# Product-key FFN: transposes that add up four heads in place of scaled diagonals, and two of eight outer products on GpSimd

### What is the reference?

```python
x = x + _L0_ffn_ref(_layernorm(x), Wq, keys, down_embed, up_embed, Wg, Wu, Wd)

def _L0_ffn_ref(hidden_states, Wq, keys, down_embed, up_embed, Wg, Wu, Wd):
    ...
    sim = jnp.einsum('pbthn,hkpn->pbthk', q, keys)
    sx, ix = jax.lax.top_k(sim[0], TOPK)
    sy, iy = jax.lax.top_k(sim[1], TOPK)
    all_scores = (sx[..., :, None] + sy[..., None, :]).reshape(b, t, HEADS, TOPK * TOPK)
    all_indices = (ix[..., :, None] * NUM_KEYS + iy[..., None, :]).reshape(b, t, HEADS, TOPK * TOPK)
    scores, pk = jax.lax.top_k(all_scores, TOPK)
    indices = jnp.take_along_axis(all_indices, pk, axis=-1)
    down = down_embed[indices]
    up = up_embed[indices]
    w = jnp.einsum('btd,bthkd->bthk', hidden_states, down)
    w = jax.nn.silu(w) * jax.nn.softmax(scores, axis=-1)
    experts_states = jnp.einsum('bthk,bthkd->btd', w, up)
    mlp = jax.nn.silu(hidden_states @ Wg.T) * (hidden_states @ Wu.T) @ Wd.T
    return mlp + experts_states
```

### Which lines change?

The eight outer products of a tile are made by ScalarE (six) and GpSimd (two, the last head of each half), none by VectorE. The row exponentials and the threshold are scaled by the inverse softmax sum beforehand (`rows`, `bar`), so each head's product has its final weight; VectorE thresholds each, into `kept` for ScalarE's and in place for GpSimd's. TensorE then transposes the four heads' chunks and adds them up in the same bank (64 transposes a tile). The diagonals, the ratios and the joining of heads are gone. ScalarE's Silus are spread between its products, the feeds of TensorE between its other steps, the similarities have banks of their own, and the loops are unrolled. The diff, cut to its core:

```diff
+        BY_ACT = [(0, 0), (0, 1), (0, 2), (1, 0), (1, 1), (1, 2)]
+        BY_POOL = [(0, 3), (1, 3)]
+        BY_DVE = []
...
-        STREAMS = 3
...
-        prod = m.sb("prod", [P, 2, SIM_HEADS, HALF])
-        kept = m.sb("kept", [P, 2, STREAMS, HALF])
+        bar, rows = m.sb("bar", [P, 2, SIM_HEADS]), m.sb("rows", [P, 2, SIM_HEADS, ROWS])
+        prod = m.sb("prod", [P, len(UNITS), HALF])
+        kept = m.sb("kept", [P, len(BY_ACT), HALF])
...
-        feed_bank = [m.bank(f"feed{i}") for i in range(3)]
-        weight_bank = [[m.bank(f"weight{h}{i}") for i in range(2)] for h in range(2)]
+        sim_bank, feed_bank, out_bank = [m.bank(f"sim{i}") for i in range(2)], [m.bank(f"feed{i}") for i in range(2)], m.bank("out")
+        WEIGHTS = 3
+        weight_bank = [m.bank(f"weight{i}") for i in range(WEIGHTS)]
+        def made(unit):
+            return prod[:, UNITS.index(unit), :]
+        def thresholded(unit):
+            return kept[:, BY_ACT.index(unit), :] if unit in BY_ACT else made(unit)
...
         def _(pe):
-                streams = STREAMS - joined(k, half)
-                for c in range(4 * bank, 4 * bank + 4):
-                    for s in range(streams):
-                        last = nc.tensor.matmul(weight_bank[half][c // 4][:, P * (c % 4):P * (c % 4) + P], kept[:, half, s, P * c:P * c + P],
-                                                diag[:, k % 2, s, :], start=(s == 0), stop=(s == streams - 1))
+            def weigh(n, half, part):
+                turn = 4 * n + 2 * half + part
+                if part == 0:
+                    pe.wait_ge(picked_ready, n * len(UNITS) + SIM_HEADS * (half + 1))
+                elif half == 1:
+                    pe.wait_ge(clipped_ready, n + 1)
+                if turn >= WEIGHTS:
+                    pe.wait_ge(mixed_ready, turn - WEIGHTS + 1)
+                for c in range(4):
+                    for h in range(SIM_HEADS):
+                        at = P * (4 * part + c)
+                        last = nc.tensor.matmul(weight_bank[turn % WEIGHTS][:, P * c:P * c + P], thresholded((half, h))[:, at:at + P],
+                                                ident[:, :], is_transpose=True, start=(h == 0), stop=(h == SIM_HEADS - 1))
+                last.then_inc(weight_ready, 1)
...
+            for n in range(TILES):
+                even, pair = n % 2 == 0, (n + 1) // 2
+                ahead = not even and n + 1 < TILES
+                weigh(n, 0, 0)
+                if even:
+                    feed(pair, SILUS)
                 if ahead:
+                    feed(pair, 0)
+                weigh(n, 0, 1)
+                if even:
+                    feed(pair, SILUS + 1)
+                if ahead:
+                    feed(pair, 1)
+                    feed(pair, 2)
+                if n + 2 < TILES:
+                    sims(n + 2)
+                if ahead:
+                    feed(pair, 3)
+                if n:
+                    mix_out(n - 1, 1)
+                if ahead:
+                    feed(pair, 4)
+                    feed(pair, 5)
+                weigh(n, 1, 0)
+                if ahead:
+                    feed(pair, 6)
+                    feed(pair, 7)
+                weigh(n, 1, 1)
+                if ahead:
+                    feed(pair, 8)
+                    feed(pair, 9)
+                mix_out(n, 0)
+            mix_out(TILES - 1, 1)
...
         def _(act):
-            def fetch(q, k):
-                n = q * T + k
-                if k >= 2:
-                    act.wait_ge(sims_ready, n - 1)
-                nc.scalar.activation(tokens[:, k % 2, :], xnT[:, bass.ds(n * P, P)], ACT.Copy).then_inc(tokens_ready, 1)
...
-            def products(q, k):
-                n = q * T + k
-                act.wait_ge(ex_ready, n + 1)
-                for half in range(2):
-                    for h in range(MADE[half]):
-                        act.wait_ge(prod_used, n * UNITS + (MADE[0] * half + (1, 3, 2, 4)[h]))
-                        for a in range(HALF_ROWS):
-                            row = X + ROWS * h + HALF_ROWS * half + a
-                            last = nc.scalar.activation(prod[:, half, h, SUBKEYS * a:SUBKEYS * a + SUBKEYS],
-                                                        ex[:, k % 2, Y + SUBKEYS * h:Y + SUBKEYS * h + SUBKEYS], ACT.Copy,
-                                                        scale=ex[:, k % 2, row:row + 1])
-                        last.then_inc(prod_ready, 1)
+            def product(n, unit):
+                half, h = unit
+                act.wait_ge(rows_ready, n + 1)
+                if n:
+                    act.wait_ge(picked_ready, count(UNITS, n - 1, unit))
+                for a in range(HALF_ROWS):
+                    last = nc.scalar.activation(made(unit)[:, SUBKEYS * a:SUBKEYS * a + SUBKEYS], ex[:, n % 2, Y + SUBKEYS * h:Y + SUBKEYS * h + SUBKEYS],
+                                                ACT.Copy, scale=rows[:, n % 2, h, HALF_ROWS * half + a:HALF_ROWS * half + a + 1])
+                last.then_inc(act_made, 1)
...
+            def spread(pair, before, units):
+                total = before + units if pair else units
+                start = before if pair else 0
+                return [range(SILUS * (start + j) // total, SILUS * (start + j + 1) // total) for j in range(units)]
+            exponentials(0)
+            for n in range(TILES):
+                silus = spread(n // 2, len(second), len(first))
+                for j, unit in enumerate(first):
+                    product(n, unit)
+                    if n % 2 == 0:
+                        for step in silus[j]:
+                            silu(n // 2, step)
+                if n + 1 < TILES:
+                    exponentials(n + 1)
+                silus = [range(SILUS * j // (len(first) + len(second)), SILUS * (j + 1) // (len(first) + len(second))) for j in range(len(second))]
+                for j, unit in enumerate(second):
+                    product(n, unit)
+                    if n % 2 and n + 1 < TILES:
+                        for step in silus[j]:
+                            silu((n + 1) // 2, step)
...
         def _(pool):
-            def diagonals(q, k):
+            for n in range(TILES):
+                for unit in BY_POOL:
+                    half, h = unit
+                    pool.wait_ge(rows_ready, n + 1)
+                    if n:
+                        pool.wait_ge(weight_ready, 4 * (n - 1) + 2 * half + 2)
+                    to, shape, at = outer(unit)
+                    nc.gpsimd.tensor_tensor(to, rows[:, n % 2, h, at].unsqueeze(2).broadcast_to(shape),
+                                            ex[:, n % 2, Y + SUBKEYS * h:Y + SUBKEYS * h + SUBKEYS].unsqueeze(1).broadcast_to(shape),
+                                            ALU.mult).then_inc(pool_made, 1)
...
         def _(dve):
+            def select(n):
...
-                nc.vector.tensor_scalar(bar[:, :], picked[:, :, TOPK - 1], 1.0 - 2.0 ** -22, None, ALU.mult)
-                tt(ratio[:, :], inverse[:, 1:4:2], total[:, 0:3:2], ALU.mult).then_inc(selected, 1)
+                nc.vector.scalar_tensor_tensor(bar[:, n % 2, :], picked[:, :, TOPK - 1], 1.0 - 2.0 ** -21, inverse[:, :], op0=ALU.mult, op1=ALU.mult)
+                tt(rows[:, n % 2, :, :], ex[:, n % 2, X:TOPS].rearrange("p (h a) -> p h a", a=ROWS),
+                   inverse[:, :].unsqueeze(2).broadcast_to([P, SIM_HEADS, ROWS]), ALU.mult).then_inc(rows_ready, 1)
...
-                both = kept[:, half, 0, :]
-                threshold(both, 0).then_inc(prod_used, 1)
-                threshold(prod[:, half, 1, :], 1).then_inc(keep_chain, 1)
-                threshold(kept[:, half, 1, :], 2).then_inc(prod_used, 1)
-                if joined(k, half):
-                    threshold(prod[:, half, 3, :], 3).then_inc(keep_chain, 1)
-                dve.wait_ge(keep_chain, linked + 1)
-                dve.wait_ge(prod_used, used + 1)
-                nc.vector.scalar_tensor_tensor(both, prod[:, half, 1, :], ratio[:, 0:1], both, op0=ALU.mult, op1=ALU.add).then_inc(prod_used, 1)
-                if own:
-                    dve.wait_ge(own_ready, n * len(OWN) + (OWN.index(half) + 1))
-                if joined(k, half):
-                    dve.wait_ge(keep_chain, linked + 2)
-                    dve.wait_ge(prod_used, used + 2)
-                    second = kept[:, half, 1, :]
-                    last = nc.vector.scalar_tensor_tensor(second, prod[:, half, 3, :], ratio[:, 1:2], second, op0=ALU.mult, op1=ALU.add)
-                else:
-                    last = threshold(kept[:, half, 2, :], 3)
-                if not own:
-                    last.then_inc(prod_used, 1)
...
+            def keep_picked(n, half):
                 if half == 0:
+                    dve.wait_ge(rows_ready, n + 1)
+                if n:
+                    dve.wait_ge(weight_ready, 4 * (n - 1) + 2 * half + 2)
+                for unit in BY_DVE:
```

(165 more changed lines are left out.)

186 lines of the change are left out of this document (25 added, 161 removed).

### What does the profiler show before the change?

The page is one execution under the profiler, slowest core; times in us unless marked ns, Lnnn a source line. Parts: engine busy times, 40 slices in busy tenths (PEclk is TensorE's granted clock), DMA queues, the critical chain, the costliest instruction groups (busy, mean ns, idle before and its releaser), DMA issues. The chain is left out here.

```text
span 1085.5 us, 17348 instructions
## 1 busy us (share of the span) xinstructions
PE 946.1 (87%) x5400; PEld 782.6 (72%) x5400; DVE 849.8 (78%) x1802; ACT 692.0 (64%) x1956; POOL 191.3 (18%) x172
## 2 busy tenths in 40 slices
PE   7888878588989889898977888873999999999997
PEld 5566666477989789888976466662877777777776
DVE  5576762769999999999996676647788888888887
ACT  4776637989898898989870866532444444444444
POOL 0133300100001100110120233300221222212220
PEclk9999999789999999999998999976999999999999
DMA  7000000000000000000000000000000000000001
GB/s 242 1 1 1 2 20 1 1 1 1 1 2 1 0 0 1 0 0 1 1 2 1 0 2 1 1 23 0 20 24 16 22 22 17 23 18 22 22 14 39
DMA packets 10665, 15.29 MB, mean 14 GB/s; under 512 B 2032, under 2 KB 8816, under 8 KB 10224
## 3 DMA queue, kind: packets, MB, share of 16 engines
q1 hardware_dynamic: 10320, 13.95, 4.3%
q10 hardware_dynamic: 288, 0.68, 0.2%
HBM read 13.58 MB, written 1.05 MB: 13 GB/s over the span
## 5 line engine op out<-in xcount | busy, mean ns | idle before, releaser
L809 ACT ACTIVATE f0t_prod<-f0t_ex 128x128 f32<-128x128 f32 x896 | 264.3, 389 | 0.9 <-DVE f0t_kept L944 0.7
L722 PE MATMUL f0t_weight<-f0t_diag,f0t_kept 128*128 128x128 f32 x1408 | 180.4, 292 | 40.9 <-DVE f0t_carrier L960 39.2
L722 PEld LDWEIGHTS f0t_weight<-f0t_diag,f0t_kept 128*128 128x128 f32 x1408 | 176.7, 208 | 44.3 <-issue 23.5
L1306 ACT ACTIVATE f1e_gate<-f1e_g 128x512 f32<-128x512 f32 x132 | 79.1, 599 | 171.9 <-PE f1e_g L1227 171.9
L1351 DVE TENSOR_TENSOR f1e_gu<-f1e_gate,f1e_u 128x512 f32<-128x512 f32 x132 | 90.8, 688 | 50.0 <-PE f1e_u L1227 29.0
L926 DVE SCALAR_TENSOR_TENSOR f0t_kept<-f0t_prod,f0t_bar 128x1024 f32<-128x1024 f32 x88 | 116.8, 1328 | 0.6
L1362 DVE TENSOR_TENSOR f1e_hid_lo<-f1e_hid,f1e_hid_hi 128x512 fp32r<-128x512 f32 x132 | 97.9, 741 | 0.1
L1358 DVE TENSOR_TENSOR f1e_hid<-f1e_gu,f1e_c 128x512 f32<-128x512 f32 x128 | 88.0, 687 | 8.4
L1313 ACT ACTIVATE f1e_hid_hi<-f1e_hid 128x512 fp32r<-128x512 f32 x132 | 82.3, 623 | 1.1 <-DVE f1e_hid L1358 1.1
L843 POOL TENSOR_TENSOR f0t_diag<-main_ident,f0t_inverse 128x128 f32<-128x128 f32 x16 | 14.3, 893 | 372.3 <-DVE f0t_ratio L909 372.3
L231 ACT ACTIVATE a1t_exps<-a1t_scores,a1t_neg_top 128x77 f32<-128x77 f32 x256 | 56.9, 404 | 31.6 <-DVE a1t_neg_top L253 31.6
(11 more groups left out here) (224 smaller groups left out, 2029.6 us busy)
## 6 DMA issues: line engine op xcount, KB each, us to landing
f1e_raw<-in_pairs SPq DMA_DIRECT2D x32, 192.0 KB, 2.4
main_x<-in_x SPq DMA_DIRECT2D x1, 1024.0 KB, 10.0
early_downT<-in_downT SPq DMA_DIRECT2D x1, 1024.0 KB, 8.5
early_up<-in_up SPq DMA_DIRECT2D x1, 1024.0 KB, 10.6
out_x<-main_x SPq DMA_DIRECT2D x4, 256.0 KB, 2.8
a0s_wk<-in_Wk SPq DMA_DIRECT2D x1, 512.0 KB, 4.2
a0s_wv<-in_Wv ACTq DMA_DIRECT2D x1, 512.0 KB, 5.2
a0s_wqT<-in_WqT SPq DMA_DIRECT2D x2, 256.0 KB, 6.8
```

What stands on the lines that cost most here:

```text
L722: last = nc.tensor.matmul(weight_bank[half][c // 4][:, P * (c % 4):P * (c % 4) + P], kept[:, half, s, P * c:P * c + P], diag[:, k % 2, s, ...
L809: last = nc.scalar.activation(prod[:, half, h, SUBKEYS * a:SUBKEYS * a + SUBKEYS], ex[:, k % 2, Y + SUBKEYS * h:Y + SUBKEYS * h + SUBKEYS] ...
L1306: nc.scalar.activation(gate[:, n % 2, :], g_bank[:, :], ACT.Silu).then_inc(silu_ready, 1)
```

### What were the times without the change?

| | |
|---|---|
| median of 3 runs | 1092.03 us (1088.67 to 1092.63) |
| the profiled execution | 1087.31 us, span 1085.5 us |
| TensorE matmul busy over the span | 946.1 us (87%) |
| VectorE busy | 849.8 us (78%) |
| ScalarE busy | 692.0 us (64%) |
| GpSimd busy | 191.3 us (18%) |
| stage of the change, steady part (264 to 552 us), of each 48 us | TensorE 44.3, VectorE 45.3, ScalarE 43.0, GpSimd 3.9 to 5.8 |

### Did it help?

Slower: a run takes 0.62% more time than it did.

| | before | after |
|---|---|---|
| median (lowest to highest), 10 runs each | 1090.03 us (1087.08 to 1092.63) | 1096.41 us (1093.6 to 1099.42) |
| profiled execution | 1087.31 us, span 1085.5 us | 1099.42 us, span 1097.6 us |

The ratio is 1.0062, with a 95% interval of 1.0044 to 1.0079: the change made the kernel slower by 0.6%.

What follows compares the result with a forecast made beforehand. ScalarE and VectorE together were to bound the stage at about 22 us a tile instead of 24.0; 2 us times 16 tiles, minus a slower start, gave 28 us less: 1064 us, 8 times in 10 between 1046 and 1094.

Steps and rivals of the forecast that it cites:

- The sums of work: Busy time per tile of the stage after the change: VectorE about 20.8 us, TensorE 19.3, ScalarE 18.8.
- transposes are one record each and run at the pace of a matmul record: TensorE in the stage: 64 transposes replace 88 matmul records at 0.118 us each, saving 2.8 us a tile.
- about 3 us of waits a tile on top of ScalarE's work: ScalarE's Silus wait for feeds issued after the first half's thresholds: about 3 us a tile added, partly inherited by VectorE.
- The cost of GpSimd: Two 1024-column GpSimd products a tile take some 13 us of GpSimd and cost VectorE about 3.1 us.
- The way to the other side that I named: GpSimd's long products slow VectorE by 6 us a tile, not 3: 24.6 us a tile, 1102 us; chance of slower 0.16.

### Why was the prediction wrong?

**Outcome.** I forecast 1064 us, 28 us less; the measured median is 1096.41 us, 6.4 us more than before (ratio 1.0062, 1.0044 to 1.0079), outside of the range of 1046 to 1094.

**Main cause.** VectorE set the pace before (45.3 of 48 us busy, 47.9 us for a pair of tiles). The change takes work from VectorE, ScalarE and TensorE, but orders it so that each waits for the next in turn: thresholds, then transposes and the feeds that TensorE issues behind them, then Silus and products, then thresholds. One turn of that ring takes 51.3 us for two tiles, while VectorE is busy some 40 us of it. Three things lengthen it, and their gains overlap. The largest effect had GpSimd: with its two products cut to a slice of 16 columns, all waits kept, the kernel took 1061.35 us, 35 us less. With the first two feeds of each pair issued ahead of the transposes and nothing else moved it took 1075.19 us, 21 us less; with both 1051.48 us. With the same two products made in full by VectorE it took 1086.34 us, 10 us less (ratio to before 0.9949, 0.9931 to 0.9967), and with matmuls added only to keep TensorE's clock up 1087.63 us, 9 us less (0.9971, 0.9953 to 0.9989). Each of these takes the kernel below the time before, so no one of them alone can be called what made it slower. Moving work that lies off the ring did nothing: with five of ScalarE's Silus put behind its products it took 1097.38 us.

**The sums of work were right.** I reckoned 20.8 us a tile for VectorE, 19.3 for TensorE and 18.8 for ScalarE. The windows give about 20.0, 20.7 and 18.3 (busy share times 25.7 us a tile). TensorE's excess fits its clock, which fell from 0.96 to 0.89. That transposes are one record each and run at the pace of a matmul record held: sixteen in 1.75 us, 0.109 us each at full clock, against 0.118.

**The step that failed: about 3 us of waits a tile on top of ScalarE's work, so 22 us a tile.** A tile took 25.7 us, and ScalarE's idle time is 25.7 - 18.3 = 7.4 us of it; VectorE's is 5.7. I had seen that ScalarE's Silus wait for feeds behind thresholds, but I added a wait to one engine's sum and did not follow the chain all the way round. The trace of the kernel after shows the loop: VectorE (22 us), TensorE (20) and ScalarE (9) in a pair of tiles, 51.3 us, which is the period. Moving the two feeds that stand on it gave 21 us, a part of which is the clock's. The wait that stood out most, 8.2 us of ScalarE for its first feed, was not to be mended from ScalarE's side: with the Silus moved behind the products VectorE's waits of 3.4 and 1.6 us ahead of them went, others of 2.2 and 1.4 us came a tile later, and the time was that of the kernel after.

**The cost of GpSimd: too large in my sum, and read wrongly.** From a GpSimd step of 256 columns that lasted 1.59 us I put two products of 1024 columns at some 13 us of GpSimd a tile and 3.1 us of loss for VectorE. They take 2.33 us each in the mean, 4.7 us a tile, and the thresholds lose about 1.9 us a tile (1.63 + 1.63 + 0.59 us in a pair of tiles). The 1.59 us were mostly waiting: GpSimd's step began at 399.71, and the VectorE threshold that was running then ended at about 400.8. So the term was oversized and the kernel slower all the same: 3.3 us of the loss in a pair lie on the ring, and behind the stretched thresholds TensorE stands idle and then runs at half clock.

**The way to the other side that I named** (long GpSimd products slow VectorE, 24.6 us a tile, 1102 us) has the right engine and comes near the time (25.7 us a tile, 1096.41 us), but that is luck, since its mechanism isn't what the trace shows: the loss was below my estimate and not twice it, and no threshold of the steady part waited for a late GpSimd product; VectorE waited for ScalarE's products and TensorE's feeds.

**TensorE's clock** was not in the sum. Behind idle stretches of 3.1 and 4.6 us the granted clock was 0.50, the 1.2 GHz level. Matmuls added only to fill those stretches raised it to 0.96 to 1.00, and the kernel took 1087.63 us, 9 us less, in spite of the added work.

**What stays open.** The ring without GpSimd and with the early feeds still takes 45.0 us a pair, with TensorE, the busiest engine, at 42.2 of 48 us; which order would bring it down to the busiest engine's work wasn't tried. How the 35 us of GpSimd's products divide between the stretched thresholds and the clock behind them is only reckoned (3.3 of 4.9 us a pair), not measured apart; nor was the share of the clock in what the early feeds and the products on VectorE gave. Why the first tiles and the tail of the stage got 14.4 us shorter, while the steady part got 20.6 us longer, wasn't looked into.

### What carries over to other kernels?

When an engine that was full is relieved, the next limit need not be another engine: follow the chain of releasers once round and add it up before adding busy times, since a ring through several engines has a period of its own. A large wait is worth removing only if it lies on that ring; moving the work that waits changed nothing here, moving the work that releases it gave 21 us, some of it by way of the clock. Before elementwise work goes from VectorE to GpSimd, compare what VectorE saves with what it loses beside it, and ask where on the ring each lies: here it saved 1.21 us a product and lost 0.96 in the mean, yet the handover made the kernel 10 us slower, since the thresholds lost 1.63 us each where the next engine waited for them, while VectorE's own products went in part into time in which it waited anyway.

### What did the runs show of the hardware?

VectorE's thresholds and GpSimd's products took turns by whole instructions. GpSimd's product of 1024 columns takes 1.90 us when VectorE isn't in its way. Issued at 418.63, 0.16 us behind the start of a threshold, it lasted 2.87 us while that threshold kept its 1.28 us; the next threshold then lasted 2.91 us, and ended 1.08 us behind GpSimd's product. The Trainium skill, "SBUF — State Buffer", section "Terms", says of the port pair that both use that the loser "fully blocks". This trace agrees, with 2.91 against 1.28 us. And a product that began where VectorE stood idle stayed at 1.90 us:

```profile
442.60 1.90 POOL L845 TENSOR_TENSOR f0t_prod<-f0t_rows,f0t_ex 128x1024 f32<-128x1024 f32 x1 [8.74 <-PE f0t_weight L716]
```

That product still stretched the threshold that came while it ran (443.70, 1.87 us). So what the overlap costs VectorE depended here on who started first, and a step of GpSimd read beside VectorE's says little of its own speed.

The clock also rose over a stretch of transposes alone: those that began at 425.06 ran at a granted clock of 0.50 up to 429.0, and from 430.0 it was 1.00, with nothing but transposes on TensorE between (three took 0.85 us, then 0.49). First two windows of TensorE (length, busy us and count, granted clock, DMA), then the transposes:

```profile
426.00:427.00 1.00, 1.00 (x6) 0.50 0.00 0
...
430.00:431.00 1.00, 1.00 (x12) 1.00 0.00 0
...
429.87 0.49 PE L716 MATMUL f0t_weight<-main_ident,f0t_kept 128*128 128x128 f32 x3
```
